# Graph-attention half of a GNN and mixture-of-experts kernel: exponentials moved ahead of v's ReLU, y rectified in one pass, its scaling moved into the addition

## What was changed

Four things are altered, in the graph half alone.

- ScalarE: y's ReLU is one pass over 128x512 without a factor instead of four with one. For groups up to 13 it moves from step g+2 (between k's and v's ReLU) to step g+3 (right behind the copy of `xnT`). The exponentials stand ahead of v's ReLU instead of behind it.
- VectorE: the addition to x is four `scalar_tensor_tensor` (y times the reciprocal, plus x) instead of one `tensor_tensor`. For groups up to 13 it moves from the end of step g+2 to step g+3, between the row maxima and the addition of vw's bias.
- VectorE: the statistics of the new x (`out_stats`) and those of the group three ahead (`x_stats`) both stand ahead of the aggregation (`bn_aggr`) in their step; before, the aggregation came first.
- VectorE: the reciprocals of the sums are taken at the end of step g+1.

```diff
--- before.py
+++ after.py
@@ -86,7 +86,8 @@
     def ln_columns(s):
         return 0 if live(s + 2) else G, 2 * G if live(s - 3) else G
 
-    GUESSES = sum(chained(s) for s in range(-3, GROUPS + 5))
+
+    LATE = GROUPS - 2
 
     bias2_dram = nc.dram_tensor("bias2_scratch", (GRAPHS, D), F32).ap()
 
@@ -481,14 +482,9 @@
                         scale=-1.0, bias=neg_max[:, par, j:j + 1], accum_out=den[:, par, j:j + 1])
                 last.then_inc(prob_ready, 1)
 
-            def relu_y(g, par):
+            def relu_y(g):
                 act.wait_ge(y_in_psum, g + 1)
-                act.wait_ge(rden_ready, g + 1)
-                for j in range(G):
-                    last = nc.scalar.activation(b_y[:, j * D:(j + 1) * D],
-                                                b_y[:, j * D:(j + 1) * D], ACT.Relu,
-                                                scale=rden[:, par, j:j + 1])
-                last.then_inc(rel_ready, 1)
+                nc.scalar.activation(b_y[:, :], b_y[:, :], ACT.Relu).then_inc(rel_ready, 1)
 
             def keep_xlT(g):
                 act.wait_ge(xlT_in_psum, g + 1)
@@ -502,13 +498,15 @@
                     act.wait_ge(xnT_in_psum, g + 1)
                     wait(act, v_in_psum, g)
                     nc.scalar.activation(xnT[:, :], b_t[:, :], ACT.Copy).then_inc(xnT_ready, 1)
+                if live(s - 3) and s - 3 < LATE:
+                    relu_y(s - 3)
                 g = s - 2
                 if live(g):
                     act.wait_ge(probT_in_psum, g + 1)
                     wait(act, y_in_psum, g)
                     nc.scalar.activation(probT[:, :], b_p[:, :], ACT.Copy).then_inc(probT_ready, 1)
                 if is_last(s - 2, GROUPS):
-                    relu_y(s - 2, c % 2)
+                    relu_y(s - 2)
                 elif live(s - 4):
                     keep_xlT(s - 4)
                 if is_last(s - 1, GROUPS):
@@ -523,17 +521,17 @@
                 if live(g):
                     act.wait_ge(k_in_psum, g + 1)
                     relu_of(kT, b_k, 1, k_ready)
+                if live(s - 1) and not is_last(s - 1, GROUPS):
+                    exponentials(s - 1, (c + 1) % 2)
                 if is_last(s - 2, GROUPS):
                     keep_xlT(s - 4)
-                elif live(s - 2):
-                    relu_y(s - 2, c % 2)
+                elif live(s - 2) and s - 2 >= LATE:
+                    relu_y(s - 2)
                 g = s
                 if live(g):
                     act.wait_ge(v_in_psum, g + 1)
                     wait(act, vw_in_psum, g)
                     relu_of(vT, b_v, 2, v_ready)
-                if live(s - 1) and not is_last(s - 1, GROUPS):
-                    exponentials(s - 1, (c + 1) % 2)
 
             run_steps(act, step, -2, 6, 12, GROUPS + 3)
 
@@ -641,13 +639,27 @@
                             ALU.add, ALU.min, neg_max[:, g % 2, j:j + 1])
                     op.then_inc(max_ready, 1)
 
-                def graph_layer_out(g):
+                def inverse_sums(g):
+                    wait(dve, x1_ready, g - 1)
+                    dve.wait_ge(prob_ready, g + 1)
+                    nc.vector.reciprocal(rden[:, g % 2, :], den[:, g % 2, :]
+                                         ).then_inc(rden_ready, 1)
+
+                def layer_out(g):
                     dve.wait_ge(rel_ready, g + 1)
-                    nc.vector.tensor_tensor(group(x_res, g), group(x_res, g), b_y[:, :],
-                                            ALU.add).then_inc(x1_ready, 1)
+                    dve.wait_ge(rden_ready, g + 1)
+                    for j in range(G):
+                        b = g * G + j
+                        op = nc.vector.scalar_tensor_tensor(
+                            graph(x_res, b), b_y[:, j * D:(j + 1) * D], rden[:, g % 2, j:j + 1],
+                            graph(x_res, b), ALU.mult, ALU.add)
+                    op.then_inc(x1_ready, 1)
+
+                def out_stats(g):
                     dve.wait_ge(x1_ready, g + 1)
                     for j in range(G):
-                        op = nc.vector.bn_stats(stats[:, odd, G + j, :], graph(x_res, g * G + j))
+                        op = nc.vector.bn_stats(stats[:, (g + 1) % 2, G + j, :],
+                                                graph(x_res, g * G + j))
                     op.then_inc(stats2_done, 1)
 
                 draining = isinstance(s, int) and s >= GROUPS
@@ -660,12 +672,25 @@
                     nc.vector.tensor_tensor(b_s[:, :], b_s[:, :], adj_sb[:, odd, :],
                                             ALU.mult).then_inc(scores_masked, 1)
                     row_max(g)
+                early_out = live(s - 3) and s - 3 < LATE
+                if early_out:
+                    layer_out(s - 3)
+                if live(g):
                     wait(dve, y_in_psum, g - 1)
                     if isinstance(g, int) and g == 0:
                         dve.wait_ge(wo_in, 16 * 2)
                     dve.wait_ge(vw_in_psum, g + 1)
                     nc.vector.tensor_tensor(by_graph(vw[:, odd, :]), by_graph(b_w[:, :]),
                                             repeat(bo_bc[:, :], G), ALU.add).then_inc(vw_ready, 1)
+                if early_out:
+                    dve.wait_ge(ln_mv_ready, s + 2)
+                    out_stats(s - 3)
+                if s >= 0 and live(s + 3):
+                    dve.wait_ge(ln_mv_ready, s + 2)
+                if live(s + 3):
+                    dve.wait_ge(x_in[odd], 16 * (i + (c + 3) // 2 + 1))
+                if s >= 0:
+                    x_stats(range(G))
                 if live(s + 2):
                     dve.wait_ge(stats1_done, s + 3)
                     wait(dve, xn_ready, s + 1)
@@ -673,23 +698,18 @@
                     dve.wait_ge(stats2_done, s - 2)
                 if chained(s):
                     wait(dve, xl_ready, s - 4)
-                if live(s + 3):
-                    dve.wait_ge(x_in[odd], 16 * (i + (c + 3) // 2 + 1))
-                g = s - 2
-                if live(g):
-                    wait(dve, rel_ready, g - 1)
-                    dve.wait_ge(prob_ready, g + 1)
-                    nc.vector.reciprocal(rden[:, par, :], den[:, par, :]).then_inc(rden_ready, 1)
-                if chained(s):
                     for j in range(lo, hi):
                         op = nc.vector.bn_aggr(mv[:, par, j, :], stats[:, par, j, :])
                     op.then_inc(ln_mv_ready, 1)
-                g = s - 1
-                x_stats(range(G))
+                if s < 0:
+                    x_stats(range(G))
                 if not draining or is_last(s - 2, GROUPS):
                     mean_sums(s - 5)
+                if live(s - 1):
+                    inverse_sums(s - 1)
                 if is_last(s - 2, GROUPS):
-                    graph_layer_out(s - 2)
+                    layer_out(s - 2)
+                    out_stats(s - 2)
                 if is_last(s - 3, GROUPS):
                     g = s - 3
                     dve.wait_ge(ln_ready, s + 3)
@@ -703,8 +723,9 @@
                     op.then_inc(last_xl_ready, 1)
                 if draining and not is_last(s - 2, GROUPS):
                     mean_sums(s - 5)
-                if live(s - 2) and not is_last(s - 2, GROUPS):
-                    graph_layer_out(s - 2)
+                if live(s - 2) and s - 2 >= LATE and not is_last(s - 2, GROUPS):
+                    layer_out(s - 2)
+                    out_stats(s - 2)
 
             run_steps(dve, step, -3, 6, 12, GROUPS + 5)
```

## What the kernel has to compute

```python
v, q, k = (relu(ln(x) @ W + b) for W, b in ((Wv, bv), (Wq, bq), (Wk, bk)))
scores = q @ k.T                                   # by graph
att = softmax(scores * adj - 9e15 * (1 - adj))
x = x + relu((att @ v) @ Wo + bo)                  # the graph half
# the expert half: by graph, mean over nodes -> router -> top 2 of 8 experts
y = sum_k w_k * (gelu(ln(x) @ W1[k] + b1[k]) @ W2[k] + b2[k])
x = x + (ln(y + ln(x)) * gamma + beta)
```

## Where the time went without the edit

| what | value |
|---|---|
| median of 3 runs | 271.51 us |
| profiled execution: its own time / its span | 273.24 us / 271.4 us |
| busy over the span: PE / DVE / ACT / POOL | 250.2 (92%) / 205.4 (76%) / 178.4 (66%) / 162.4 (60%) us |
| time between two successive transpositions of probabilities in mid graph half (64.06 and 71.21 us) | 7.15 us |
| busy in the 16 us from 72 to 88 us: PE / DVE / ACT / POOL | 15.51 / 13.01 / 13.95 / 13.07 us |
| granted TensorE clock in those 16 us | 1.00 |
| share of the chain that ended last, whole span: exponentials (L479) / y's ReLU (L488) | 10% / 4% |

### Profiler output for the unedited kernel

The page is one execution under the profiler, slowest core; times in us unless marked ns, Lnnn a source line. Parts: engine busy times, 40 slices in busy tenths (PEclk is TensorE's granted clock), DMA queues, the critical chain, the costliest instruction groups (busy, mean ns, idle before and its releaser), DMA issues.

```text
span 271.4 us, 6628 instructions
## 1 busy us (share of the span) xinstructions
PE 250.2 (92%) x1774; PEld 214.7 (79%) x1774; DVE 205.4 (76%) x883; ACT 178.4 (66%) x556; POOL 162.4 (60%) x280
## 2 busy tenths in 40 slices
PE   8599999999999999998869999999999999999960
PEld 6267766677667777767738999999999999999960
DVE  2345767888777776666661348999999999999996
ACT  1158888888888888877162666666666666666630
POOL 5877598888888888546400333445555555555542
PEclk9899999999999999999965899999999999999996
DMA  6632425242432221391203766677778676868112
GB/s 196 187 93 56 126 77 155 80 147 87 129 105 81 76 70 54 96 317 49 79 22 116 213 208 200 214 243 210 249 216 245 217 223 194 235 217 256 57 41 77
DMA packets 50314, 40.14 MB, mean 148 GB/s; under 512 B 3675, under 2 KB 45750, under 8 KB 50278
## 3 DMA queue, kind: packets, MB, share of 16 engines
q1 hardware_dynamic: 48128, 35.83, 41.7%
q10 hardware_dynamic: 2054, 3.68, 5.4%
q0 software_dynamic: 96, 0.20, 0.2%
HBM read 14.90 MB, written 4.23 MB: 70 GB/s over the span
## 4 chain that ended last, share of the span: by engine, by line
PE 66%; ACT 16%; issue 6%; DVE 5%; POOL 4%; DMA 1%; POOLq 0%; SPq 0%; ACTq 0%; DVEq 0%
ACT prob L479 10%; PE bank_q L1017 6%; PE bank_q L936 5%; PE bank_k L936 5%; PE bank_k L1017 5%; PE bank_p L1017 5%; PE bank_y L890 5%; PE bank_v L1028 5%; PE bank_s L1028 5%; PE bank_w L1028 5%; PE bank_y L1017 5%; PE bank_t L1028 5%; ACT bank_y L488 4%; PE bank_p L882 4%; PE bank_t L882 3%
## 5 line engine op out<-in xcount | busy, mean ns | idle before, releaser
L439 POOL TENSOR_SCALAR z_var<-mv 128x4 f32<-128x4 f32 (+1 forms) x17 | 3.3, 195 | 54.3 <-DVE mv L813 54.2
L820 DVE SCALAR_TENSOR_TENSOR xl_res<-xl_res,mv,gamma_bc 128x128 f32<-128x128 f32 x64 | 34.6, 543 | 0.0
L428 POOL TENSOR_TENSOR xl_res<-xl_res,b2bc 128x512 f32<-128x512 f32 x15 | 19.6, 1309 | 20.1 <-DMA b2bc<-bias_scratch 20.1
L646 DVE TENSOR_TENSOR x_res<-x_res,bank_y 128x512 f32<-128x512 f32 x16 | 11.0, 688 | 24.5 <-ACT bank_y L488 24.5
L395 POOL TENSOR_TENSOR rstd<-ln_var,neg_half 128x8 f32<-128x8 f32 (+1 forms) x21 | 28.3, 1349 | 0.0
L378 POOL TENSOR_SCALAR xn<-x_res,neg_mean,rstd 128x128 f32<-128x128 f32 x64 | 28.0, 455 | 0.5
L830 DVE SCALAR_TENSOR_TENSOR x_res<-xl_res,rstd,x_res 128x128 f32<-128x128 f32 x64 | 28.1, 477 | 0.0
L378 POOL TENSOR_SCALAR xl<-x_res,neg_mean,rstd 128x128 f32<-128x128 f32 x60 | 26.3, 453 | 1.6
L574 ACT ACTIVATE hT<-bank_k,w_pick 128x128 f32<-128x128 f32 x64 | 18.3, 368 | 13.1 <-PE bank_k L1017 13.1
L574 ACT ACTIVATE hT<-bank_q,w_pick 128x128 f32<-128x128 f32 x64 | 18.3, 369 | 11.9 <-PE bank_q L1017 11.9
L574 ACT ACTIVATE hT<-bank_y,w_pick 128x128 f32<-128x128 f32 x64 | 18.3, 369 | 10.5 <-PE bank_y L1017 10.5
(11 more groups left out here) (126 smaller groups left out, 695.8 us busy)
## 6 DMA issues: line engine op xcount, KB each, us to landing
w_pick<-w_sb SPq DMA_DIRECT2D x124, 129.0 KB, 2.5
x_res<-in_x SPq DMA_DIRECT2D x16, 256.0 KB, 3.3
adj_sb<-in_adj SPq DMA_DIRECT2D x16, 256.0 KB, 3.0
xl_res<-xl SPq DMA_DIRECT2D x16, 256.0 KB, 2.3
out<-x_res SPq DMA_DIRECT2D x15, 256.0 KB, 3.4
b2bc<-bias_scratch ACTq DMA_DIRECT2D x14, 256.0 KB, 3.5
w_sb<-in_L_ffn_W SPq DMA_DIRECT2D x1, 1024.0 KB, 5.9
b2bc<-bias_scratch SPq DMA_DIRECT2D x1, 256.0 KB, 3.5
```

The lines of the kernel that those rows point to most:

```text
L820: vec.scalar_tensor_tensor(graph(xl_res, b), graph(xl_res, b), mv[:, g % 2, j, 0:1], gamma_bc[:, :], ALU.subtract, ALU.mult).then_inc(z_sc ...
```

## Expected

The prediction took the two-step loop through xl, 7.5 us a step against TensorE's 6.7, to set the pace: about 9 us lost against 6 us won, +2.5 us in sum, giving 274.0 us, range 267.5 to 277.0.

## Timing with the edit

Change in run time: +2.3%.

The changed kernel took 278.1 us (median of four runs, 276.13 to 278.92) against 271.27 us (four runs, 270.92 to 272.25): a ratio of 1.023 with a 95% interval of 1.0193 to 1.0267. It is 6.8 us slower.

The account below looks back on a forecast made before the run.

Parts of the forecast that it names:

- The wait for the exponentials goes: TensorE's weight loads in the graph half: 0.43 us idle a step vanishes in about 15 steps, some 6 us won.
- The loop: Row maxima through aggregation and xl to the next scores: 15.0 us for two steps, 7.5 a step against TensorE's 6.7.
- The price of the waits: TensorE waiting for xl, from step 4 to 14: five times 1.6 us and once 0.9, about 9 us lost.
- The end of the graph half costs nothing: Between last exponentials and router: four additions instead of one cost what the shorter ReLU saves; nothing much added.

## Afterwards

### Why the direction was right and the size wrong

The main cause: the change moved four additions and two sets of statistics on VectorE in front of the second norm's aggregation. From the masking of the scores to that aggregation VectorE now took 4.87 us instead of 2.35. That made a loop over two steps (row maxima, additions, statistics, aggregation, GpSimd's xl, which is the second norm's output, its transposition on TensorE, then q, k, y, v and the next scores) 15.13 us long, where the kernel before took 14.30 us for two steps, so TensorE waited 1.6 us for xl in every second step. With xl's transposition alone moved from ahead of q to behind k on TensorE (and its copy likewise on ScalarE), the kernel fell from 278.1 to 266.1 us and two steps from 15.14 to 13.41 us.

- **The wait for the exponentials goes: right, its gain in part by luck.** The forecast was 0.43 us in some 15 steps, 6 us. TensorE's undisturbed step is 6.63 us against 7.15, so 0.52 us, but only in the eleven steps from step 4 to step 15 (counted from TensorE's first transposition of the first norm's output): 5.7 us. The three steps before that took 18.03 us before and 18.31 after. One of them gained 0.32 us and another lost 0.55, where TensorE waited 0.69 us for v's ReLU, which now stands behind the exponentials; with the exponentials back behind it that step took 6.53 us as before. More gain in fewer steps came out near the forecast.
- **The loop: right.** The three parts (masking to aggregation, aggregation to xl's end, xl's transposition to the scores' end) were forecast at 4.9, 4.65 and 5.4 us and came out at 4.87, 4.64 and 5.46, with 0.16 us of handovers. With one addition in place of four (and four scaled ReLUs on ScalarE again), which takes 0.44 us less from start to start, two steps took 14.70 us, 0.44 less; with the second set of statistics behind the aggregation they took 14.69 us. Both brought the time down to 273 to 274 us, some 1.7 us of it because neither trace has the half-clock stretch told below. Putting the exponentials back behind v's ReLU left it at 277.8 us.
- **The price of the waits: wrong, and this is the step that failed.** The prediction charged five waits of 1.6 us and one of 0.9, 9 us in all. The stretch from step 4 to step 15 lost 12.7 us. Six waits were there, of 1.97, 1.70, three times 1.64 and 1.17 us, 9.8 us together. A wait costs more than its idle time: a step with a wait of 1.64 us takes 8.50 us where one without takes 6.63, so 1.87 us. That is what the loop itself says, 15.13 us less two undisturbed steps of 6.63; the forecast subtracted two steps of 6.7 from 15.0. In the rows the 0.23 us beyond the idle time are 0.16 us by which the transposition of the probabilities and that of xl overlap when nothing is waited for (they start 0.44 us apart, and one lasts 0.60), and 0.07 us from xl's transposition to q's projection (0.50 us against 0.43). Without a wait xl's weight load starts 0.06 us ahead of its matmuls, and with one at the same time, which would account for the second part; this is argued and no run isolates it. Over the six waits such rests make 1.2 us. And after the first and longest wait the granted clock fell to 0.53 for 3.3 us, which stretched the time from the start of q's projection to that of v's by 1.7 us (4.28 us against 2.61 at full clock): that step took 10.43 us, the others with a wait of 1.64 or 1.70 us 8.5 to 8.6. With 12.7 lost and 5.7 won the middle of the graph half grew by 7.0 us; the forecast had 8.9 less 6.45, which is 2.5.
- **The end of the graph half costs nothing: right.** From step 15 on, 159.94 us before and 159.67 after.

How sure the clock's part is: the half-clock stretch is in the one trace of the changed kernel. In two variants of the changed kernel (one addition in place of four; the exponentials back behind v's ReLU) the same step has waits of 1.65 and 1.66 us, the clock stays at 1.00, and q's to v's projection take 2.61 us. The four runs of the changed kernel had spans of 276.3, 276.2, 274.2 and 277.0 us with mean granted clocks of 0.962, 0.962, 0.967 and 0.961; the one with the highest mean clock is 2 us shorter than the next, which fits a stretch that comes in most runs but not all. No run isolates it. The Trainium skill, page "TensorE: Matmul & The Clock Gate", section "HAM oscillation — how this bites in real kernels", describes a loop in which waits for data of about 3 to 5 us let the clock fall, so that the next tile starts cold. In this trace a fall followed a wait of 1.97 us, shorter than those, and only once; after the later waits of 1.70 and 1.64 us the clock stayed at 1.00.

The Trainium skill, page "Perfetto Trace Analysis", section "Optimization Strategy", says to take the gaps of the engine that should be saturated and find the semaphore that it waits for; that leads straight to xl here, the releaser of the four waits of up to 1.64 us between 56 and 116 us. It adds that a gap that keeps coming back can mean too few buffers. Here a new place in the list removed it, with the same buffers.

### What to carry to other kernels

With engines that work through fixed lists, trace each moved operation to what it now stands in front of, and add up every loop that comes back to its start, over two steps as well as one; divide by the steps it spans and compare with the busiest engine's step. Slack is as good as speed: with the same additions and statistics the kernel was 6.8 us slower or 5.5 us faster than before, by whether xl was wanted 1.7 us earlier or later. Price such a loop by its length less the undisturbed steps that it spans, and not by the idle time of the waiting engine, which came out smaller (1.64 us against 1.87).

### What was not expected of the hardware

- A TensorE wait of 1.97 us was followed, just over a microsecond after work had resumed, by 3.3 us at a granted clock of 0.53, close to the 1.2 GHz level; k's projection then took 1.70 us from start to start instead of 0.86. Waits of 1.70 us and less, in the same trace, were not followed by a fall.
- An aggregation directly behind the statistics that it reads idles 0.23 us for their result. Independent work between the two hides this, so that moving 0.78 us of such work out of the loop shortened it by only 0.46 us.
- VectorE's four scaled additions from PSUM on 128x128 started 1.04 us apart as a block (66.49 to 67.53, the start of the operation behind them), with 344 ns for one by the trace, against 0.60 us for the one addition on 128x512 (64.57 to 65.17 in the run that had it).
